# Two-layer cross-attention in fp32 split parts: setup loads by quarter, setup work and the last block's work in another order

### What does this kernel compute?

```python
# x: (4, 1024, 512), ctx: (4, 64, 512), float32
# layer 0: one head over the context, then a projection with tanh
attn = softmax(x @ ctx.T); ti = attn @ ctx
h = tanh(concat([x, ti]) @ trans_W + trans_b) + x
# layer 1: 16 heads of 32, keys and values from the same context
Q, K, V = h @ Wq.T + bq, ctx @ Wk.T + bk, ctx @ Wv.T + bv      # split into heads
a = softmax(Q @ K.T * 32 ** -0.5) @ V                          # heads merged
y = h + (a @ Wo.T + bo)
out = (y - mean(y)) * rsqrt(var(y) + 1e-5) * gamma + beta
```

### What does the change do?

Three parts are joined.

- Loads: w2, the first block of x and wk are loaded in four pieces each, with a semaphore for each piece, and ScalarE splits a piece when it has come. cw_b of the first batch is loaded from cw_out on chip instead of from its scratch.
- Order of setup and first step: parts of wk between the two context parts; half of a projection behind the context's part of the chunk ahead; the first attention scores and their softmax ahead of layer 0's probabilities of the second block; wo's low parts on GpSimd mostly ahead of the first step. ScalarE's wait for the V store moves from ahead of the first step to the first copy into pT_s.
- Last block: ScalarE copies the last probabilities, and both engines work the attended parts, ahead of norms; ScalarE normalises tiles 0 and 1, VectorE finishes tiles 2 and 3 with gamma and beta; the root's small operations become tensor_scalar.

```diff
@@ sync
-            load_w("w2", w2)
-            load_x(slice(0, BLOCK))
-            load_w("wk", wkT)
+            load_by_chunk(raw["w2"], w2, w_in["w2"])
+            load_by_chunk(xf, xT[:, 0:BLOCK], x0_in)
+            load_by_chunk(raw["wk"], wkT, w_in["wk"])
...
             sp.wait_ge(kv_lo, CW_PARTS)
+            for half in range(2):
+                sp.dma_start(cw_b[half * KEYS:(half + 1) * KEYS, :, :].bitcast(F32), cw_out[0:KEYS, :, 0, :].bitcast(F32)).then_inc(cw_in, 16)
             store_scratch(cw_scr, cw_out, cw_scr_out)
...
-            sp.wait_ge(cw_scr_out, 16 * BATCHES)
-            load_cw(0)
...
-            for t in range(TILES):
-                if t == TILES - 1:
-                    sp.wait_ge(last_tile_done, 1)
+            for t in (2, 0, 1, 3):
+                if t >= 2:
+                    sp.wait_ge(last_tile_done, t - 1)
@@ tensor, first step
                 if not st.has_prev:
                     layer0_proj_x(st, 1, 0)
+                    attn_scores(st, 0, 1)
                     layer0_probs_T(st, 1)
+                    layer0_proj_x(st, 1, 1)
                     layer0_proj_ctx(st, 1, 0)
+                    layer0_proj_ctx(st, 1, 1)
+                    attn_scores(st, 0, 2)
@@ tensor, setup
-            for c in range(2):
-                layer0_proj_x(first, 0, c)
-                if c == 0:
-                    layer0_probs_T(first, 0)
-            for c in range(2):
-                layer0_proj_ctx(first, 0, c)
+            layer0_proj_x(first, 0, 0)
+            layer0_probs_T(first, 0)
+            layer0_proj_x(first, 0, 1, ks[:2])
+            layer0_proj_ctx(first, 0, 0)
+            layer0_proj_x(first, 0, 1, ks[2:])
+            layer0_proj_ctx(first, 0, 1)
...
-            pe.wait_ge(q_lo, first.at(0, PART))
+            attn_scores(first, 0, 0)
+            layer0_scores_T(first, 1)
             context_products("wv", wv_s, (1,), out_ps[::-1])
-            layer0_scores_T(first, 1)
-            attn_scores(first, 0, 0)
@@ scalar
             def probs_T_hi(st, t):
+                if t == 0 and not st.has_prev:
+                    act.wait_ge(v_scr_out, 16 * BATCHES)
...
+                def normalise7(t):
+                    act.wait_ge(last_root_step, ROOT7_DONE[t] + 1)
+                    act.activation(r7[:, t, :], r7[:, t, :], ACT.Identity, bias=offset7[:, t:t + 1],
+                                   scale=rstd7[:, t:t + 1]).then_inc(ln_done, PART)
...
                 exp7_by_head(1, 0)
+                exp7_by_head(1, 1)
                 probs7_T_hi(0)
-                exp7_by_head(1, 1)
...
                 probs7_T_hi(2)
-                normalise(Step(BLOCKS - 1), -1, 0)
-                normalise(Step(BLOCKS - 1), -1, 1)
                 probs7_T_hi(3)
-                normalise(Step(BLOCKS - 1), -1, 2)
+                for t in range(3):
+                    normalise(Step(BLOCKS - 1), -1, t)
+                for c in range(CHUNKS):
+                    attended7_hi(1, c)
                 normalise(Step(BLOCKS - 1), -1, 3)
                 deviation(0)
-                for c in range(CHUNKS):
-                    attended7_hi(1, c)
-                for t in range(1, TILES):
-                    deviation(t)
+                deviation(1)
+                normalise7(0)
+                normalise7(1)
+                deviation(2)
+                deviation(3)
...
-            split_hi("wk")
+            context_hi(0, cw_out[:, HI, 0, :], sc_ps[:, 0:D])
+            split_hi("wk", (0,))
+            context_hi(1, cw_out[:, HI, 1, :], sc_ps[:, D:2 * D])
+            split_hi("wk", (1, 2, 3))
...
             scores0(first, 1)
+            probs_exp(first, 0, 0)
+            probs0_exp(first, 1)
             context_hi(K_PARTS + 1, v_out[:, HI, 1, :], out_ps[0])
-            probs0_exp(first, 1)
             probs0_T(first, 1)
-            probs_exp(first, 0, 0)
...
-            act.wait_ge(v_scr_out, 16 * BATCHES)
@@ vector, last block
+                    dve.tensor_scalar(ysq7[:, tile], rstd7[:, tile], rstd7[:, tile], -0.5, ALU.mult, ALU.mult).then_inc(last_root_step, 1)
...
+                    dve.tensor_scalar(offset7[:, tile], mv7[:, t, 0:1], rstd7[:, tile], -1.0, ALU.mult, ALU.mult).then_inc(last_root_step, 1)
...
                 sums7(0)
-                residual_stats(st, 0)
                 max7(1)
                 scaled7(1)
+                residual_stats(st, 0)
                 residual_stats(st, 1)
                 max7(2)
+                summed7(1)
                 shift7(2)
                 probs7_T_lo(0)
-                summed7(1)
+                sums7(2)
                 residual_stats(st, 2)
-                sums7(2)
...
                 residual7_stats(1)
-                dve.wait_ge(ln_done, st.at(0, PER_BLOCK))
-                normalise7(0)
                 attended7_lo(1)
-                normalise7(1)
+                root7(0)
+                root7(1)
                 residual7_stats(2)
-                normalise7(2)
-                t = TILES - 1
-                residual7_stats(t)
-                root7(t)
+                centred7(2)
+                root7(2)
+                scaled_result7(2)
+                residual7_stats(3)
+                centred7(3)
+                root7(3)
+                scaled_result7(3)
@@ vector, setup
+            shifted(first, 0, 0)
             probs0(first, 1)
             context_lo(K_PARTS + 1, v_out[:, :, 1, :], out_ps[0])
-            shifted(first, 0, 0)
@@ gpsimd
                 if st.has_prev:
                     inverse_root(st, -1)
+                else:
+                    wo_lo((CHUNKS - 1,))
...
-                if not st.has_prev:
-                    wo_lo()
-                else:
+                if st.has_prev:
                     affine(st, -1, 0)
...
-                residual7_bias(0)
-                residual7_bias(1)
+                for t in range(TILES):
+                    residual7_bias(t)
                 norm7(1)
                 norm7(2)
                 norm7(3)
-                residual7_bias(2)
-                residual7_bias(3)
...
-                for t in range(TILES - 1):
+                for t in range(2):
                     affine7(t)
...
             probs_norm(first, 0, 0)
+            wo_lo(range(CHUNKS - 1))
```

More of the change, by code:

```diff
@@ L137, in build @@
         mv7 = sb("mv7", [P, TILES, 2])
-        var7, rstd7, ysq7 = (sb(n, [P, TILES]) for n in ("var7", "rstd7", "ysq7"))
+        var7, rstd7, ysq7, offset7 = (sb(n, [P, TILES]) for n in ("var7", "rstd7", "ysq7", "offset7"))
         def ps(name, shape):
@@ L168, in build @@
         r7 = xf
+        ROOT7_DONE = (4, 9, 14, 18)
         def flat(ap, n):
@@ L186, in build @@
         bias_in, rows_in = sem("bias_in"), sem("rows_in")
-        w_in = {n: sem(f"{n}_raw_in") for n in raw}
+        by_chunk = ("w2", "wk")
+        w_in = {n: [sem(f"{n}_raw_in{c}") for c in range(CHUNKS if n in by_chunk else 1)] for n in raw}
+        x0_in = [sem(f"x0_in{c}") for c in range(CHUNKS)]
         x_in, ctx_in, cw_in, k_in, v_in = (sem(n) for n in ("x_in", "ctx_in", "cw_in", "k_in", "v_in"))
@@ L208, in build @@
         root_step, consts_made = sem("root_step"), sem("consts_made")
+        centred7_done = sem("centred7_done")
         sum7_step, av7, att7_hi, att7_lo, hT7_done, hT7_copied, hT7_biased, stats7_step = (
@@ L262, in load_w, with load_by_chunk @@
             def load_w(n, src):
-                sp.dma_start(raw[n][:, :, :], src.rearrange("(c p) n -> p c n", p=P)).then_inc(w_in[n], 16)
+                sp.dma_start(raw[n][:, :, :], src.rearrange("(c p) n -> p c n", p=P)).then_inc(w_in[n][0], 16)
+            def load_by_chunk(dst, src, done):
+                for c in range(CHUNKS):
+                    sp.dma_start(dst[:, c, :], src[c * P:(c + 1) * P, :]).then_inc(done[c], 16)
             def store_scratch(scr, src, done):
@@ L411, in layer0_probs_T, with layer0_proj_x @@
                 mm.then_inc(p0T_done, PER_BLOCK)
-            def layer0_proj_x(st, d, c):
-                if c == 0:
+            def layer0_proj_x(st, d, c, ks=ks):
+                if ks[0] > 0:
+                    pass
+                elif c == 0:
                     pe.wait_ge(x_hi, st.at(d, PER_BLOCK))
@@ L426, in layer0_proj_x @@
                 split_products(acc[c % 2], lambda l, k: w1_s[:, l, k, c * P:(c + 1) * P], lambda l, k: x_s[:, l, k, :],
-                               ks, True, False)
+                               ks, ks[0] == 0, False)
             def layer0_proj_ctx(st, d, c):
@@ L530, in step @@
                     layer0_proj_x(st, 1, 0)
+                    attn_scores(st, 0, 1)
                     layer0_probs_T(st, 1)
+                    layer0_proj_x(st, 1, 1)
                     layer0_proj_ctx(st, 1, 0)
+                    layer0_proj_ctx(st, 1, 1)
+                    attn_scores(st, 0, 2)
                 else:
                     layer0_proj(st, 1, 0)
```

(64 more changed lines are left out.)

### What did one profiled run look like?

The page is one execution under the profiler, slowest core; times in us unless marked ns, Lnnn a source line. Parts: engine busy times, 40 slices in busy tenths (PEclk is TensorE's granted clock), DMA queues, the critical chain, the costliest instruction groups (busy, mean ns, idle before and its releaser), DMA issues.

```text
span 493.1 us, 7415 instructions
## 1 busy us (share of the span) xinstructions
PE 466.5 (95%) x2456; PEld 392.0 (79%) x2456; DVE 348.6 (71%) x499; ACT 236.4 (48%) x386; POOL 278.3 (56%) x256
## 2 busy tenths in 40 slices
PE   7989989899999999999999999999999999998952
PEld 6868868688887888888887888788887888887741
DVE  3964479748784697549784787559774878568786
ACT  5653445552466235743467316832467226556440
POOL 1412016663468646693578555783668555945694
PEclk9989989999999999999999999999999999999987
DMA  8999031300031300510040301310031100100022
GB/s 299 322 260 222 8 97 36 123 1 1 2 93 59 86 0 7 165 45 0 0 125 24 85 0 39 131 43 0 7 122 45 43 1 0 66 21 2 1 86 85
DMA packets 36252, 33.92 MB, mean 69 GB/s; under 512 B 22400, under 2 KB 22912, under 8 KB 36224
## 3 DMA queue, kind: packets, MB, share of 16 engines
q1 hardware_dynamic: 36224, 33.57, 22.6%
HBM read 20.98 MB, written 12.58 MB: 68 GB/s over the span
## 4 chain that ended last, share of the span: by engine, by line
PE 77%; DVE 10%; DMA 4%; issue 3%; ACT 3%; POOL 1%; SPq 1%; ACTq 0%; DVEq 0%; POOLq 0%
PE acc L354 26%; PE out_ps L354 25%; PE sc_ps L354 13%; PE pT_ps L480 4%; PE pT_ps L503 3%; PE acc L390 2%; DMA cw_b<-cw_scr 2%; DVE pT_s L995 2%; PE acc L434 1%; PE acc L435 1%; DMA hf<-w 1%; ACT pT_s L738 1%; DMA cw_scr<-v_bd 1%; DVE hf L930 1%; DVE ysq L1102 1%
## 5 line engine op out<-in xcount | busy, mean ns | idle before, releaser
L354 PE MATMUL acc<-x_s,w_s 128*128 128x512 f32 x384 | 96.7, 402 | 0.4 <-ACT hf L709 0.4
L1212 POOL TENSOR_TENSOR s<-s,rden 128x1024 f32<-128x1024 f32 x28 | 58.4, 2087 | 64.1 <-DVE rden L990 63.3
L354 PE MATMUL out_ps<-wo_s,act_s 128*128 128x512 f32 x360 | 91.8, 401 | 0.0
L354 PEld LDWEIGHTS acc<-x_s,w_s 128*128 128x128 f32 x384 | 71.7, 192 | 15.5 <-ACT hf L709 0.8
L354 PEld LDWEIGHTS out_ps<-wo_s,act_s 128*128 128x128 f32 x360 | 65.4, 188 | 13.8 <-issue 0.2
L1216 POOL TENSOR_TENSOR r<-r,bcast 128x512 f32<-128x512 f32 x28 | 36.9, 1334 | 41.4 <-ACT r L748 41.4
L734 ACT ACTIVATE s<-s 128x1024 f32<-128x1024 f32 x28 | 29.8, 1063 | 48.1 <-DVE s L979 48.1
L354 PEld LDWEIGHTS sc_ps<-k_bd,q_s 128*128 128x128 f32 x360 | 48.1, 194 | 3.8 <-DVE s L979 1.4
L354 PE MATMUL sc_ps<-k_bd,q_s 128*128 128x256 f32 x360 | 49.4, 288 | 1.0 <-DVE s L979 1.0
L354 PE MATMUL out_ps<-act_s,wq_s 128*128 128x512 f32 x192 | 47.4, 396 | 1.7 <-DVE act_s L934 1.7
L1239 POOL TENSOR_TENSOR r<-r,bcast 128x512 f32<-128x512 f32 x28 | 36.4, 1299 | 21.8 <-ACT r L752 21.8
(11 more groups left out here) (163 smaller groups left out, 794.6 us busy)
## 6 DMA issues: line engine op xcount, KB each, us to landing
xf<-xT SPq DMA_DIRECT2D x8, 1024.0 KB, 5.7
out<-r SPq DMA_DIRECT2D x28, 256.0 KB, 2.0
cw_b<-cw_scr SPq DMA_DIRECT2D x8, 256.0 KB, 4.0
hf<-w SPq DMA_DIRECT2D x1, 1024.0 KB, 6.4
hf<-wkT SPq DMA_DIRECT2D x1, 1024.0 KB, 10.7
r<-w SPq DMA_DIRECT2D x1, 1024.0 KB, 12.2
s<-wqT SPq DMA_DIRECT2D x1, 1024.0 KB, 14.1
cw_scr<-v_bd SPq DMA_DIRECT2D x4, 256.0 KB, 3.6
```

The lines of the kernel that those rows point to most:

```text
L354: mm = pe.matmul(out_ap, stat(a, k), mov(b, k), start=first and k == ks[0] and j == 0, stop=last and k == ks[-1] and j == 2)
L1212: pool.tensor_tensor(p, p, rden[:, t, :].unsqueeze(2).to_broadcast((P, HEADS, KEYS)), ALU.mult).then_inc(p_norm, PART)
```

### How fast was the old version?

| what | value |
|---|---|
| median of 3 runs | 492.11 us (491.81 to 493.22) |
| the profiled execution's own time | 494.89 us |
| its span in the profile | 493.1 us |
| busy: TensorE / VectorE / GpSimd / ScalarE | 95% / 71% / 56% / 48% |
| mean granted TensorE clock | 0.983 of full speed |
| TensorE busy from 20.0 to 31.8 us | 9.86 of 11.80 us, clock 1.00 |
| TensorE busy from 31.8 to 41.5 us | 9.31 of 9.70 us, clock 0.82 |
| TensorE busy from 470 to 480 us | 6.35 of 10.00 us, clock 0.84 |
| TensorE busy from 480 to 493 us | 4.16 of 13.00 us, clock 0.76 |

### What was predicted before the run?

TensorE was taken to bound the kernel in its unchanged looped middle, with waits at both ends; 1.5 + 1.9 + 1.3 + 2.5 + 4.8 = 12.0 us took 492.1 to 480.1 us, with a range of 475.5 to 486.0 us.

### Did it help?

Change in run time: -1.7%.

| | before | changed |
|---|---|---|
| median | 492.67 us (491.81 to 493.65, 4 runs) | 484.01 us (483.13 to 486.32, 4 runs) |
| the profiled execution's own time | 494.89 us | 484.78 us |
| its span | 493.1 us | 483.0 us |
| mean granted clock | 0.983 | 0.988 |

The ratio is 0.9832, with a 95% interval of 0.9808 to 0.9856. That is 8.3 us (7.1 to 9.5 us) of 492.67 us, or 1.7%: clear of the noise, and under 2%. The two profiled executions lie 10.1 us apart; that of before (494.89 us) was above its kernel's timed runs, so lengths within a profile say more here than the distance between the two.

The account below looks back on a forecast made before the run.

Parts of the forecast that it names:

- 7.2 us for setup and first step: Before the loop: 1.5 us from w2, 1.9 and 1.3 us from cw_b, about 2.5 us in the first step.
- 4.8 us for the last block: Kernel's end: last 24 matmuls start almost 5 us earlier; VectorE's serial tail keeps part, leaving 4.8 us.
- The chance of 0.96 for "faster": Whole kernel: chance 0.96 that it gets faster, against 0.02 for the same and 0.02 for slower.
- The w2 load in quarters lets TensorE start earlier: Setup: TensorE begins on w2's first quarter; 1.5 us back of a 1.84 us wait, as every chunk is still split.
- Loading cw_b on chip takes away a wait of 1.96 us and the lower clock behind it: Setup: no DRAM round trip saves 1.9 us; without the pause, 1.3 us of the lower clock's cost returns.
- The setup keeps all of that: Setup and end: what is won at either end should stay won, as the change leaves the looped middle alone.
- The reordered softmax work of the first step brings 2.5 us: First step: reordered softmax and wo's earlier split remove about 2.5 us of TensorE's waits (1.00, 1.69 us) and slow running.
- the slower end that was feared from it: First step: later V store and wo's parts hold up ScalarE and GpSimd, TensorE's clock falls: 494 us; slower, chance 0.02.

### Why was the prediction right in direction and too large in size?

The main cause of the measured outcome: TensorE lost waits in the setup and in the first step, and the loop kept all of that lead. In the two profiles the lead is 7.7 us at block 0's attended products and still 7.7 us where the last block begins. With the last block left as it was, the other parts alone took the kernel from 493.75 to 486.84 us, 6.9 us. The last block added 2.4 us in the profiled executions. By the times, it brought 3.9 us (2.8 to 5.5 us) changed alone, and about 1.3 us on top of the other parts. The whole change measured 8.3 us by the ratio of the times, 10.1 us between the two profiles. The forecast was 12.0 us: 7.2 us for setup and first step, 4.8 us for the last block. The sign and the main mechanism came out. That 7.2 us lies so near to 7.7 us is in part luck: two terms were too small, and a loss was left out. The chance of 0.96 for "faster" came out by the sign; if only more than 2% is called faster, it was too sure, as the gain is 1.7%.

- *The w2 load in quarters lets TensorE start earlier: 1.5 us.* It did, by 1.39 us (9.19 to 7.80 us), and 0.4 us more came up to the second chunk of the projection, where the lead is 1.82 us.
- *Loading cw_b on chip takes away a wait of 1.96 us and the lower clock behind it: 3.2 us.* The mechanism is right and the size was too small: behind that wait and the twelve slow matmuls the lead had grown from 1.82 to 6.08 us, 4.3 us. With it went 1.96 us of waiting, 1.55 us of those matmuls (4.46 to 2.91 us) and a second wait of 0.38 us. With only this load put back through DRAM, TensorE waited 4.48 us for it, the clock went to 0.50, and the first attended products came 5.5 us later. By the ratios the time rose by 2.5 us; against a kernel with the direct load on the same chip, and with the clock in the last block allowed for, by 3.3 us or more.
- *The setup keeps all of that.* It did not: 2.3 us of the 6.08 us went back. The transfer of wv was issued at 21.35 us, before at 19.41 us, and ScalarE waited 1.21 us for it; its tanh came later by that, and TensorE paused 0.90 us for the tanh. That left 5.02 us. Then the first of the two product groups of the queries took 6.04 us for 5.66 us, and ScalarE waited 1.93 us for block 1's x, whose split TensorE needed behind a pause of 0.54 us. At block 1's context scores 3.74 us were left.
- *The reordered softmax work of the first step brings 2.5 us.* It brought 4.0 us (3.74 to 7.71 us). The waits of 1.00 and 1.69 us became 0.40 and 0.37 us, a third wait, of 0.73 us for layer 0's probabilities, vanished, and so did a slow stretch (twelve matmuls in 2.93 us, later 1.60 us). The later V store held nothing up: the first probability copy shows no wait for it. So the slower end that was feared from it did not come about.
- *The last block: copies and attended parts ahead of norms let the last products start almost 5 us earlier, and of this 4.8 us reach the end.* This is the term that was sized wrong, by half. Counted from the block's first transposes, the last 24 products started 3.8 us and ended 5.3 us earlier. But only 2.4 us reached VectorE's last operation. The sum counted that VectorE's serial tail sets the end and keeps part; it did not count three prices:
  - A new pause. The new order of exponentials and sums brought the fourth output tile of the block before 1.7 us forward, while VectorE's chain to the attended products got no shorter (13.34 us, against 13.13 us before). TensorE paused 2.62 us and did 24 products at a clock of 0.63, in 4.59 us for 3.11 us. With matmuls added in the pause the last block was 1.25 us shorter. With the old order of this half put back, the pauses were 0.51, 1.31 and 0.43 us, the clock stayed full, and the kernel took 2.1 us less by the ratios.
  - The table of the square root. Moved behind the attended parts and a norm, its 1.28 us load stood in front of VectorE's first root, which waited 1.34 us. With the first square root ahead of the attended parts the kernel took 2.5 us less by the ratios, and the root started 1.4 us earlier in its block.
  - VectorE against GpSimd. The centring operations read two tensors in SBUF while GpSimd multiplies and adds: 1.84 and 1.42 us for work that takes 0.75 us alone. That is 1.8 us in the tail, of which the two orders above won back 1.1 to 1.2 us by chance. The Trainium skill states (SBUF — State Buffer, Who interferes with whom) that a VectorE instruction with two SBUF inputs contends with a GpSimd instruction that reads SBUF. The traces agree, and which engine pays changes: where the centring and GpSimd's operation started within 0.03 us of each other they took 1.84 and 1.26 us, where the centring started 0.20 us ahead they took 0.74 and 1.66 us. No run took GpSimd's work away, so this cause rests on these pairs of lines and is not shown by an experiment.

What stays open: why the last block brought 3.9 us by the median when changed alone, about 1.3 us on top of the other parts, and 2.4 us in both profiles. At full clock behind the pause it would be 3.65 us by the profile's lengths, and the lower clock did not come in every execution; how often it comes was not counted. In six of the eight profiles the stretch from the first attended products to the last block took 345.35 to 345.50 us; with the last block alone changed it took 346.43 us, with cw_b through DRAM 347.42 us, and why is not known. Of the setup's and the first step's parts only the load of cw_b was taken back by itself; the sizes of the others are read from two profiles.

### What carries over to other kernels?

A wait that TensorE loses ahead of a stretch that it bounds alone is kept to the end (here 7.7 us over 345 us), and the lower clock behind a pause is to be counted with it. So are the waits that it uncovers: here 2.3 us of 6.1 us went back to transfers and splits that did not keep up with it. At the end of a kernel, where another engine's serial tail is last, moving TensorE forward pays only as far as that tail's own inputs move: follow the tail's first operation to everything that it waits for, a table load included, and look at what the neighbour engine does while it runs. An order that brings one TensorE group forward without its successor only makes a pause, and the pause can cost the clock; nearly the same idle time in three short parts (2.25 us) did not cost it here.

### What did the runs show of the hardware?

- The same pause of 2.62 us in the same place was followed by the lower clock in two profiled executions (24 products in 4.59 us, the changed kernel and the last block alone) and by the full clock in two others (3.11 us, with cw_b through scratch and with the table early). In the kernel before a pause of 2.30 us was followed by the full clock (24 products in 3.10 us), and the next one, of 2.75 us, by a mean of 0.77 (24 products of 512 columns in 7.40 us, later 5.90 us at full clock). The Trainium skill states (TensorE: Matmul & The Clock Gate, What's actually happening) that the chip's watch over TensorE runs free of when the kernel starts. The four executions with the pause of 2.62 us agree with that, though they do not prove it.
- A table load took 1.28 us, and the square root followed it at once (0.02 us later). In ScalarE's idle time ahead of the attended parts it held VectorE up by nothing; behind a norm it cost 1.34 us of VectorE's time.
- A VectorE centring (128x512, two inputs in SBUF, 0.75 us alone) that started within 0.03 us of a GpSimd multiplication took 1.80 to 1.84 us, and GpSimd's 1.26 or 1.27 us, in four profiles (the changed kernel, the last block alone, cw_b through scratch, the pause filled). Started 0.20 us ahead of it (table early), or 0.22 us (the old order), it took 0.74 or 0.81 us, and GpSimd's 1.66 or 1.71 us.
- Small VectorE operations on 128x1 took 0.21 us each as tensor_scalar beside a busy GpSimd, where scalar_tensor_tensor and tensor_tensor in their place took 0.69 and 1.20 us before the change; the tensor_tensor took 0.16 us with GpSimd idle.
